# Rounding block-scaled weights on TensorE, and another order of TensorE's work in a cross-attention

## The diff under test

In L0x TensorE's instructions are ordered differently and 16 throwaway matmuls are added. Between the later stages there are fewer of them. For the weights, the host now lays each block's 32 elements apart, so that blocks stand side by side. ScalarE writes scaled absolute values in bfloat16, VectorE finds the block maxima by pairwise bfloat16 maxima, makes the rounding constant of each element in bfloat16 and adds it to the float32 weight in place. TensorE multiplies that sum by the identity and subtracts the constant with a negated identity in the same bank (`mx_round`), ScalarE copies the bank out as bfloat16, VectorE clips it (`mx_clip`), TensorE transposes 1024 columns at a time (`mx_turn`). GpSimd has no part in it any more.

```diff
-        FILL = {"L0x": 4, "L0F": 8, "L1": 7, "L1x": 5, "L2": 7, ...
+        FILL = {"L0x": 4, "L0F": 2, "L1": 0, "L1x": 3, "L2": 7, ...
-        FILL_DOWN = {"L1": 7, "L1x": 4, "L2": 0, "L3": 7}
+        FILL_DOWN = {"L1": 0, "L1x": 1, "L2": 0, "L3": 7}
...
 # TensorE, L0x
                 most(0, range(4))
                 w.wait_ge(*at("identR"))
-                warm(psum[2], FILL_MAXIMA["L0x"])
+                warm(psum[2], 6)
+                most(1, (0, 1))
+                warm(psum[2], 4)
+                most(1, (2,))
+                warm(psum[2], 3)
                 carry(0)
-                most(1, (0, 1))
-                most(1, (2,))
                 turn_max(0)
+                w.wait_ge(*at("l0xq", 3))
+                warm(psum[7], 2)
                 most(1, (3,))
                 less_high(0)
                 most(2, (0,))
+                warm(psum[7], 2)
                 scores(0, range(4))
+                warm(psum[2], 2)
+                most(2, (1,))
+                warm(psum[2], 1)
                 carry(1)
-                most(2, (1,))
                 turn_max(1)
                 most(2, (2,))
                 less_high(1)
                 most(2, (3,))
+                warm(psum[3], 2)
                 scores(1, (0, 1))
...
 # TensorE, the weights
+            def mx_round(j):
+                n, k0 = j // 2, 2 * (j % 2)
+                for k in (k0, k0 + 1):
+                    bk = take(MXP[j][k - k0], "mxv", j)
+                    c = mxw[n % 2][:, 512 * k:512 * k + 512]
+                    w.wait_ge(*at("mxs", j))
+                    w.wait_ge(*at("nidentb"))
+                    mm(bk[:, :], ident[:, :], mxraw[:, 2048 * n + 512 * k:2048 * n + 512 * k + 512], start=True)
+                    mm(bk[:, :], nidentb[:, :], c, stop=True).then_inc(*inc("mxP", j))
...
 # ScalarE: sizes, rounded values
+            def mx_sizes(n):
+                w.wait_ge(*at("load", "mxraw", n))
+                if n == 2:
+                    w.wait_ge(*at("mxTz", 1))
+                for half in range(2):
+                    o_ = 1024 * half
+                    e.activation(mxw[n % 2][:, o_:o_ + 1024], mxraw[:, 2048 * n + o_:2048 * n + o_ + 1024], ACT.Abs,
+                                 scale=2.0 ** 22 * (1 - 2.0 ** -9)).then_inc(*inc("mxA", n))
+
+            def mx_rounded(j):
+                n, k0 = j // 2, 2 * (j % 2)
+                w.wait_ge(*at("mxP", j))
+                for k in (k0, k0 + 1):
+                    e.copy(mxw[n % 2][:, 512 * k:512 * k + 512], psum[MXP[j][k - k0]][:, :]).then_inc(*inc("mxv", j))
...
 # ScalarE, order
             ready(ACT.Silu)
-            for i in range(2):
-                mx_weight(i)
+            mx_sizes(1)
+            mx_rounded(0)
             hT_copy("L0F")
...
 # VectorE, mx_blocks(n) and mx_clip(j)
+                e.tensor_tensor(most[:, :, 0:run], sizes[:, :, 0:run], sizes[:, :, run:2 * run], ALU.max).then_inc(*inc("mxm", n, 0))
+                for level in range(1, 5):
+                    run //= 2
+                    w.wait_ge(*at("mxm", n, level - 1))
+                    e.tensor_tensor(most[:, :, 0:run], most[:, :, 0:run], most[:, :, run:2 * run], ALU.max
+                                    ).then_inc(*inc("mxm", n, level))
...
+                e.tensor_tensor(c, c, cut(c0, groups).unsqueeze(2).broadcast_to([128, groups, 32, nb]), ALU.max
+                                ).then_inc(*inc("mxc", n))
+                w.wait_ge(*at("mxc", n))
+                for k in range(2):
+                    x_ = mxraw[:, 2048 * n + 1024 * k:2048 * n + 1024 * k + 1024]
+                    e.tensor_tensor(x_, x_, mxw[n % 2][:, 1024 * k:1024 * k + 1024], ALU.add).then_inc(*inc("mxs", 2 * n + k))
...
+                w.wait_ge(*at("mxv", j))
                 w.wait_ge(*at("mxb", n, 3))
+                e.tensor_tensor(v, v, hi, ALU.min).then_inc(*inc("mxu", "w", j))
+                w.wait_ge(*at("mxu", "w", j))
+                e.tensor_tensor(v, v, lo, ALU.max).then_inc(*inc("mxk", j))
...
 # VectorE, order
             mx_blocks(0)
-            for i in range(2):
-                mx_weight(i)
             l0x_out()
             norm("L0F", x[:, :], "x", "L0x")
-            for i in range(2, 4):
-                mx_weight(i)
+            mx_clip(0)
+            mx_blocks(1)
             gate(0, ("silu0", 0), ("gate0", 0, 1), 5, 512, ("gated0", 0))
-            mx_blocks(1)
             gate(1, ("silu0", 1), ("gate0", 1, 1), 7, 512, ("gated0", 1))
-            mx_weight(4)
+            mx_clip(1)
+            q8_weight(0)
             norm_sum("L1")
-            for i in range(5, 7):
-                mx_weight(i)
+            mx_clip(2)
             k_copy("L1", 2)
+            maxima("L1")
             mx_blocks(2)
-            maxima("L1")
-            q8_weight(0)
             conv_diagonal()
             normalise("L1")
...
-            for i in range(7, 9):
-                mx_weight(i)
+            mx_clip(3)
+            mx_clip(4)
             maxima("L1x")
...
-            mx_weight(9)
+            mx_clip(5)
             norm_sum("L1F")
             w.wait_ge(*at("norm", "L1F"))
             mx8(h[:, :], gq[:, 0:256], 8, ("h",), 0)
-            for i in range(10, 12):
-                mx_weight(i)
             for half in range(2):
                 gate(half, ("mxsilu", half), ("mxg", half, 1), 2 + 2 * half, 512, ("inter", half))
```

More of the change, by code:

```diff
@@ L9 @@
 I32 = mybir.dt.int32
+I16 = mybir.dt.int16
 U32 = mybir.dt.uint32
@@ L21 @@
 EXPONENT = 0x7F800000
+EXPONENT16 = 0x7F80
 EPS = 1e-5
@@ L27 @@
 MXH = 1024
-MXW = [(n, k) for n in range(3) for k in range(4)]
 TOGETHER = {
@@ L41 @@
     "pe_heads": ("qz", "kz", "vz", "pv", "oTz", "turned"),
[L42 removed]
+    "pe_mx": ("mxP", "mxTz", "hqTz", "mxg", "gqTz"),
     "pe_readout": ("x2s", "x2t", "x2o"),
@@ L216, in build @@
         mxl = sb("mxl", 96)
-        mxb = cut(sb("mxb", 192)[:, :], 3)
-        mxw = [sb(f"mxw{n}", 1024) for n in range(2)]
+        mxb = [cut(sb(f"mxb{n}", 256, BF)[:, :], 4) for n in range(2)]
+        mxw = [sb(f"mxw{n}", 2048, BF) for n in range(2)]
+        nidentb = sb("nidentb", 128, BF)
         ctxR = cut(w1[:, 1536:1792], 2)
-        mxq = [sb(f"mxq{n}", 512, BF) for n in range(2)]
         gated = sb("gated", 1024)
@@ L244, in build @@
         QBANK = [(0, slice(0, 256)), (1, slice(0, 256)), (7, slice(0, 256)), (7, slice(256, 512))]
[L246 to L252, removed]
+        MAXB = [(3, 4, 5, 6), (0, 1, 3, 0), (1, 0, 1, 0), (1, 0, 1, 0)]
+        MXP = [(1, 2), (0, 1), (1, 2), (4, 5), (2, 7), (6, 7)]
+        MXZ = [1, 0, 0, 0, 0, 7]
         DEPTH = {"L1": 16, "L1x": 16, "L2": 32, "L3": 18}
@@ L258, in build @@
         AFTER = {p: L for p, L in zip(STAGES, STAGES[1:])}
-        FILL = {"L0x": 4, "L0F": 8, "L1": 7, "L1x": 5, "L2": 7, "L2x": 1, "L2F": 1, "L3": 7, "L3q": 4, "L3x": 7, "L3F": 8}
+        FILL = {"L0x": 4, "L0F": 2, "L1": 0, "L1x": 3, "L2": 7, "L2x": 1, "L2F": 1, "L3": 7, "L3q": 4, "L3x": 7, "L3F": 8}
         FILL_MAXIMA = {"L0x": 6}
         FILL_EXP = 2
-        FILL_DOWN = {"L1": 7, "L1x": 4, "L2": 0, "L3": 7}
+        FILL_DOWN = {"L1": 0, "L1x": 1, "L2": 0, "L3": 7}
         def tensor_program(e, w):
@@ L584, in l1 @@
                 values("L1", take(3, "v", "L1"), l1qkv[:, :, 512:768], hT, 256)
-                mx_weight(4)
+                mx_turn(1)
                 seed("L1", (4, 1, 2, 3, 0))
@@ L588, in l1 @@
                 softmax_values("L1")
+                mx_round(3)
+                mx_turn(2)
                 down("L1", "l1o", [("oT", "L1", c) for c in range(2)], oT, l1o)
@@ L621, in l1x @@
                 project(bk, lambda dc, c: wqdT[:, dc, first(c):first(c) + 128], hT, False, L="L1x").then_inc(*inc("qz", "L1x"))
+                mx_turn(3)
                 seed("L1x")
@@ L624, in l1x @@
                 softmax_values("L1x")
+                mx_round(5)
                 q8_weight(1)
-                for i in range(7, 9):
-                    mx_weight(i)
+                mx_turn(4)
                 out_features("L1x", q8t, ("q8", "o"))
@@ L679, in l0f @@
                         i.then_inc(*inc("gate0", half, n))
-                for i in range(2, 4):
-                    mx_weight(i)
+                    if half == 0:
+                        mx_turn(0)
+                mx_round(1)
                 bk = residual("L0F", 3)
@@ L687, in l0f, with mx_turn @@
                 i.then_inc(*inc("down", "L0F"))
[L690 to L698, removed]
+            def mx_round(j):
[7 more added lines that the diff above has]
+                    mm(bk[:, :], nidentb[:, :], c, stop=True).then_inc(*inc("mxP", j))
+            def mx_turn(j):
+                n, k0 = j // 2, 2 * (j % 2)
+                bb = take(MXZ[j], "mxT", j)[:, :].bitcast(BF)
+                w.wait_ge(*at("mxk", j))
+                for k in (k0, k0 + 1):
+                    for q in range(4):
```

(115 more changed lines are left out.)

28 lines of the change are left out of this document (5 added, 23 removed).

## What the kernel has to compute

```python
def _L0_xattn_ref(target, source, target_mask, source_mask, Wq, bq, Wk, bk, Wv, bv):
    # 16 heads of 8 features; 256 target and 256 source places
    ...
    dot = jnp.einsum('bhdt,bhds->bhts', q, k) / math.sqrt(HEAD_DIM)
    mask = target_mask[:, :, :, None] * source_mask[:, :, None, :]
    dot = mask * dot - (1.0 - mask) * NEG
    amap = jax.nn.softmax(dot, axis=-1) * mask
    out = jnp.einsum('bhts,bhds->bhdt', amap, v)

def _quantize_elem(x, ebits, mfrac, max_norm):
    ax = jnp.abs(x)
    priv = jnp.floor(jnp.log2(jnp.where(ax == 0, 1.0, ax)))
    priv = jnp.maximum(priv, float(-2 ** (ebits - 1) + 2))
    scale = jnp.exp2(priv - mfrac)
    return jnp.clip(jnp.round(x / scale) * scale, -max_norm, max_norm)

def _quantize_mx(x, ebits, mfrac, emax_elem, max_norm):
    xb = x.reshape(shp[:-1] + (shp[-1] // 32, 32))
    amax = jnp.max(jnp.abs(xb), axis=-1, keepdims=True)
    sexp = jnp.floor(jnp.log2(jnp.where(amax == 0, 1.0, amax))) - emax_elem
    ...
    return _quantize_elem(xb / scale, ebits, mfrac, max_norm) * scale

# L1F: q_w = _quantize_mx(w, 2, 1.0, 2.0, 6.0) for w_gate, w_up (1024x256) and w_down (256x1024)
```

## The kernel as it stood

| what | before |
|---|---|
| time, median of 3 runs | 245.49 us (245.31 to 245.93) |
| profiled execution: time, span of its slowest core | 244.21 us, 242.4 us |
| busy: TensorE, VectorE, ScalarE, GpSimd | 214.3, 147.3, 70.2, 56.5 us |
| chain that ended last: TensorE, VectorE, issue, GpSimd | 59%, 16%, 12%, 6% |
| GpSimd: constant added (L1584), taken off (L1586) | 12 x 1746 ns, 12 x 1324 ns |
| VectorE maxima in L0x (L1196) | 16 x 688 ns |
| ScalarE exponentials in L0x (L969) | 16 x 600 ns |

### Its profile

One profiled execution on the slowest core, in us unless ns is written; L12 is line 12 of the kernel. 1 busy time (PEld: TensorE's weight loads), 2 busy tenths in 40 slices (PEclk: granted clock), 3 DMA queues, 4 the chain that ended last, 5 costly groups with the idle time before them and its releaser, 6 DMA issues.

```text
span 242.4 us, 4477 instructions; the slowest of 8 cores (239.8 to 242.4 us)
## 1 busy us (share of the span) xinstructions
PE 214.3 (88%) x1905; PEld 166.5 (69%) x1906; DVE 147.3 (61%) x294; ACT 70.2 (29%) x158; POOL 56.5 (23%) x59
## 2 busy tenths in 40 slices
PE   7987999998989798888248899988999999998985
PEld 4864654476958785784113589977999986784784
DVE  2377727966859965887999344543192646494511
ACT  2253542615322032263151203144211301161020
POOL 4010000456557300640471510000023500000000
PEclk9999755899999799999875999999999999999999
DMA  5999999569947000049200000070000000000000
GB/s 99 283 303 349 339 338 270 190 175 300 325 149 260 3 4 3 0 110 296 96 1 0 3 0 3 3 260 0 3 0 3 0 0 0 3 3 0 0 3 23
DMA packets 7402, 25.43 MB, mean 105 GB/s; under 512 B 1571, under 2 KB 4803, under 8 KB 5973
## 3 DMA queue, kind: packets, MB, share of 16 engines
q1 hardware_dynamic: 7382, 25.15, 33.2%
HBM read 24.99 MB, written 0.16 MB: 104 GB/s over the span
## 4 chain that ended last, share of the span: by engine, by line
PE 59%; DVE 16%; issue 12%; POOL 6%; ACT 3%; DMA 2%; SPq 0%; POOLq 0%; DVEq 0%
PE bank L270 58%; POOL mxw L1584 3%; POOL mxq L1586 2%; DMA w<-in_w 2%; DVE h L1148 2%; DVE mxw L1337 1%; POOL rstd L1579 1%; DVE ng L1196 1%; DVE mxw L1342 1%; DVE x L1316 1%; DVE mxb L1316 1%; ACT hT L908 1%; DVE mxw L1339 1%; DVE stats L1141 1%; PE bank L291 1%
## 5 line engine op out<-in xcount | busy, mean ns | idle before, releaser
L1584 POOL TENSOR_TENSOR mxw<-mxw 128x512 f32<-128x512 f32 x12 | 21.0, 1746 | 47.2 <-DVE mxw L1342 47.2
L1579 POOL TENSOR_TENSOR rstd<-mv,mhalf 128x1 f32<-128x1 f32 x12 | 6.6, 550 | 103.2 <-DVE mv L1144 103.2
L270 PE MATMUL bank<-identb 128*128 128x512 bf16 x103 | 27.2, 402 | 0.0
L270 PE MATMUL bank<-hT,w 128*128 128x128 f32 x172 | 22.4, 292 | 2.5 <-ACT hT L908 1.8
L270 PEld LDWEIGHTS bank<-hT,w 128*128 128x128 f32 x172 | 21.3, 205 | 3.9 <-issue 2.3
L270 PE MATMUL bank<-ident,ng 128*128 128x128 f32 (+1 forms) x192 | 20.4, 320 | 2.6 <-DVE ng L1228 1.5
L270 PEld LDWEIGHTS bank<-ident,ng 128*128 128x128 f32 (+1 forms) x192 | 17.7, 172 | 4.5 <-DVE ng L1228 1.7
L270 PEld LDWEIGHTS bank<-identb 128*128 128x128 bf16 x103 | 10.1, 104 | 11.1 <-issue 2.6
L908 ACT COPY hT<-bank 128x128 f32<-128x128 f32 x22 | 4.8, 270 | 40.2 <-PE bank L291 40.2
L1586 POOL TENSOR_TENSOR mxq<-mxw 128x512 bf16<-128x512 f32 x12 | 15.9, 1324 | 0.9
L979 ACT ACTIVATE E<-bank 128x512 f32<-128x512 f32 x16 | 9.6, 597 | 20.2 <-PE bank L270 20.2
(11 more groups left out here) (261 smaller groups left out, 424.4 us busy)
## 6 DMA issues: line engine op xcount, KB each, us to landing
w2f<-in_w2f SPq DMA_DIRECT2D x1, 4104.0 KB, 19.2
mxraw<-in_mx SPq DMA_DIRECT2D x3, 1024.0 KB, 18.7
w0f<-in_w0f SPq DMA_DIRECT2D x3, 1024.0 KB, 13.9
w<-in_t SPq DMA_DIRECT2D x3, 768.0 KB, 7.4
w<-in_w SPq DMA_DIRECT2D x1, 2048.0 KB, 29.3
w0f<-in_w2f SPq DMA_DIRECT2D x1, 2048.0 KB, 9.0
mxraw<-kernels SPq DMA_DIRECT2D x1, 2048.0 KB, 11.7
w<-in_w SPq DMA_DIRECT2D x4, 256.0 KB, 5.0
```

The source lines that it names most:

```text
L270: return e.matmul(out, lhsT, rhs, start=start, stop=stop, skip_group_check=True)
L1579: e.tensor_tensor(rstd[:, :], mv[:, 1:2], mhalf[:, :], ALU.pow).then_inc(*inc("rstd", L))
L1584: e.tensor_tensor(u, u, c, ALU.add).then_inc(*inc("mxp", *key))
```

## Expected

TensorE was taken to carry most of the chain of waits. Terms -2.5, +2.5, -2.3, -3.8 and -1 sum to -7.1 us, so 238.4 us from 245.49, range 233.5 to 243.5.

## Timing with the edit

Change in run time: +7.5%.

The changed kernel took 263.92 us (median, 262.84 to 264.40) where the kernel before took 245.42: a ratio of 1.0751 (95% interval 1.0711 to 1.0791). A decrease of 7.1 us was forecast.

A forecast was written before the change was run, and what follows sets the result against it.

The forecast's parts named there:

- at worst fall again in L0x: Slower case: half clock despite added matmuls costing 3.9 us, 16-bit work no faster; 247.3 us; slower by over 0.3%: chance 0.09.
- L0x, forecast -2.5: From 24 to 48 us: sixteen throwaway matmuls fill TensorE's waits for VectorE and keep its clock up; -2.5 us.
- L0F, forecast +2.5: ScalarE's hT copy waits behind more weight work, VectorE's clips and maxima precede the first gate, GpSimd no longer delays; +2.5 us.
- L1, forecast -2.3: Attention maxima no longer wait until 81.6 us behind the third weight's block maxima, scores being there from about 79.3; -2.3 us.
- TensorE's new products: Twelve float32 and twelve bfloat16 products, some 9 us, stand where TensorE waits for a norm or normalisation, mostly replacing fillers.
- L1F, forecast -3.8: The gate, held until 125.4 us by two chunks of weight work, has nothing ahead of it now; -3.8 us.
- The step on the wait: The gate waited until 125.4 us though silu and product were ready at 121.5; that wait goes.
- GpSimd's silence, forecast -1: GpSimd's 37 us fall away, and with them VectorE's slow operations beside it (1.67 us for 0.60); -1 us.
- The 16-bit operations: In the slower case, 16-bit maxima and clips run no faster per element than float32, the feed-forward stretch costing 5 us.

## Review

### Why the prediction was wrong

**The main cause of the 263.9 us is TensorE's granted clock.** Six cores fell to 0.8125 at 143 to 144 us and stayed there, but for one stretch of 3.4 us at 0.50, until the end. They took 259.5 to 261.0 us, while the two that kept their clock took 243.2 and 244.7 us. L2F, which the change leaves as it was, took 45.04 us on the fallen cores and 37.03 on the others. Mean clocks by core, in the execution whose profile is shown:

```profile
core 4: 261.0 us, clock 0.892
core 6: 243.2 us, clock 0.979
```

The prediction had no term for this. In it the clock could at worst fall again in L0x, from the full 2.4 GHz to the half of 1.2; nothing was set aside for a clock that falls where the kernel is unchanged. Nothing in the trace of the kernel before shows the level between them.

The Trainium skill, "TensorE: Matmul & The Clock Gate", Part 1, describes such a level: a peak-current limiter that takes a whole die to 13/16 of the clock. The level agrees with the 0.8125 of the records. The reach doesn't: cores 6 and 7 kept full clock while 4 and 5, of the same die, fell.

Whether the change brings the fall about is open. For it speaks that all five first executions of the changed kernel had it (four to six cores at 259.5 us or more in each), and none of the four of the kernel before (245.31 to 245.93 us). Against it speaks that the very same source had none in seventeen later executions on two chips, with the same full clock in L0x, and that the kernel before had two executions of 257.9 and 260.3 us in fifteen, with mean clocks down to 0.844 on the slow cores. These two have no trace, so whether they fell to 0.8125 isn't known; but a loss of 12 to 15 us comes without the change, and the change alone doesn't bring the fall. The chip of the first occasion isn't on record, so the chip, the moment and the change can't be told apart, and as no later run reproduced the fall, no edit could be tried against it.

**Where no core falls to 0.8125, the change still costs about 1%** (246.91 us against 245.33, and 247.64 against 244.81), against the 2.9% less that was forecast. The steps that failed here are the price of the new work in the stages around the weights (L0F too low, L1x at nothing) and a slower write in L1F that had no term. Term by term, by the medians of the cores without that fall:

- L0x, forecast -2.5: right in its mechanism, measured -4.55. The sixteen added throwaway matmuls hold the clock at 1.00 where it was 0.50 from 30 to 42 us, and the stage went from 36.94 to 32.39 us. With the old order and six of them back, the changed kernel took 251.53 us instead of 246.91 on the same chip. The new order without the added matmuls left the stage at 36.95 us, and the first seven alone let the clock fall and the kernel take 251.30 us. But with only this part changed and the weights rounded as before, the stage took 34.64 us, 2.3 less and about as forecast, as VectorE's weight chunks then held back the stage's output; with only the weights changed it took 36.89. The other 2.2 us need both, the clock and VectorE free of those chunks, and no term had that.
- L0F, forecast +2.5: right in kind, measured +4.34. Two absolute values of 1.05 us and two copies of 0.59 now stand ahead of ScalarE's hT copy, and VectorE clips (two operations of 0.69) and scales and rounds a weight of L1x (2.4 us) before it turns to L1's norm: the down products ended at about 69.7 us, and the norm's statistics began at 70.9. TensorE's rounding was counted too low as well, and not all of it stands in a wait. A chunk took 1.08 us (0.86 for the float32 product, 0.22 for the bfloat16 one), 13 us for twelve and not some 9, and two of them held up the down products, whose input VectorE had written by 64.65 us (core 6):

```profile
63.69 1.02 PE L267 MATMUL bank<-mxraw,ident 128*128 128x512 f32 x2
63.96 0.69 DVE L1396 TENSOR_TENSOR gated<-E,bank 128x512 f32<-128x512 f32 x1 [2.00 <-PE bank L267]
64.55 0.38 PE L267 MATMUL bank<-mxw,nidentb 128*128 128x512 bf16 x1
64.76 1.02 PE L267 MATMUL bank<-mxraw,ident 128*128 128x512 f32 x2
...
66.27 3.62 PE L267 MATMUL bank<-w0f,gated 128*128 128x256 f32 x16
```

- L1, forecast -2.3: measured -0.92. The attention maxima no longer wait for block maxima, but a rounding round of TensorE and a clip stand in the stage now. The maxima start 9.7 us after the norm's power on GpSimd (71.64 to 81.34) instead of 10.8 (70.76 to 81.51), and VectorE waits 3.2 us for the scores. Three of the eight cores before took 21.7 us in it and five 23.1, those that had 3.4 us at 0.50 at 81 us. All take 22.15 now, so against the former three it is 0.4 us longer and the gain is again one of clock.
- L1x, no term: measured +1.88. The forecast had TensorE's new products stand where it waits; here the work behind them stands in front of something. The rounding products end and ScalarE then has a copy of rounded values (1.07 us for two), the wpT copy (0.60) and a turned weight (1.04) ahead of the oT copy. Timeline of the changed kernel:

```profile
111.73 1.07 ACT L1061 CAST mxw<-bank 128x512 bf16<-128x512 f32 x2 [1.16 <-PE bank L267]
...
112.63 0.38 PE L563 MATMUL bank<-ident,q8t 128*128 128x128 f32 x2
112.69 0.60 ACT L1046 COPY wpT<-bank 128x512 f32<-128x512 f32 x1
...
113.16 1.04 ACT L1070 COPY mxT<-bank 128x1024 bf16<-128x1024 bf16 x1
...
114.07 0.42 ACT L1025 COPY oT<-bank 128x256 f32<-128x256 f32 x1
```

  The oT copy starts 1.44 us after its transposes did (112.63 to 114.07), where it was 0.42 us before (111.43 to 111.85).
- L1F, forecast -3.8: measured -0.73. The step on the wait was right: the first gate started 6.2 us after the norm's power on GpSimd (116.50 to 122.69) instead of 10.6 (114.71 to 125.33). Missed was one line of the diff, the last of the activations' rounding. The host lays blocks side by side now, so VectorE writes its bfloat16 result in steps of 8 or 16 elements: `dst.rearrange("p (k n) -> p n k", n=nb)` in place of a contiguous `d3`. It took 2.29 us twice and 1.29 us once where it took 0.69 and 0.43, 4.1 us more, all ahead of a transpose that TensorE waits for. With that output written contiguously and the float8 input read in the permuted order, the kernel took 243.49 us instead of 247.64, and 0.5% less than the kernel before; L1F then took 16.25 us, 5.4 less than before.
- GpSimd's silence, forecast -1: the slow operations are gone, and the term was too small. In the kernel before, two operations of VectorE on 8 and 16 columns took 1.24 and 1.22 us in L1F, each as GpSimd subtracted a rounding constant (from 116.57 and from 126.90 us). The same two take 0.17 now, which is 2.1 us of that stage, hidden in its -0.73 by the slower writes. Before and after:

```profile
116.64 1.24 DVE L1298 TENSOR_SCALAR mxl<-mxl 128x8 f32<-128x8 f32 x1
```

```profile
118.41 0.17 DVE L1336 TENSOR_SCALAR mxl<-mxl 128x8 f32<-128x8 f32 x1
```

- The 16-bit operations, which the forecast feared might be no faster than float32: VectorE's 16-bit clips took 0.69 us for 1024 elements, the time that 512 of float32 took, so that didn't come. The Trainium skill, "VectorE: DVE Perf Modes", in the perf-mode tier table, has 1224 ns for a bfloat16 tensor_tensor of 2048 elements; here that took 1218 ns, with a broadcast operand.

The medians of the stages add up to 0.0 us, and still the kernel is 1.6 to 2.8 us slower. The medians leave out what strikes a few cores in each stage. By the mean of the eight cores in the same two profiled executions L0x gives 4.6 us, L1 0.4 and L1F 0.6, while L0F costs 5.0, L1x 1.9 and L2 0.2, which comes to the 1.5 us by which the mean span grew. Over all executions, but for the two of 257.9 and 260.3 us, the mean core took 243.7 us instead of 241.4 on one chip and 243.6 instead of 241.6 on the other. What strikes single cores is the clock. Three cores of the profiled execution of 248.17 us:

```profile
core 2: 241.5 us, clock 0.979
core 3: 244.7 us, clock 0.965
...
core 5: 246.4 us, clock 0.958
```

Cores 3, 5 and 7 had a stretch of 3.4 us at 0.50 between 53 and 60 us, and their L0F took 23.2 to 23.3 us instead of 21.65; core 5 had another at 104 us and took 24.31 us instead of 22.72 in L1x. The same windows of core 5 and of core 2:

```profile
54.00:60.00 6.00, 5.01 (x30) 5.04 (x31) 5.18 (x13) 1.44 (x5) 0.00 (x0) 0.72 0.98 323
```

```profile
54.00:60.00 6.00, 5.71 (x54) 5.73 (x55) 5.73 (x13) 1.76 (x3) 0.00 (x0) 1.00 1.00 328
```

Ahead of it TensorE has little to do, in the wait for ScalarE: from ScalarE's value copy to the first product on hT it was busy for 2.8 of 5.2 us on core 5 (49.77 to 54.99). In the kernel before, which ran eight throwaway matmuls there to the changed one's two, it was 2.4 of 3.3 us (54.22 to 57.54, core 2). That alone doesn't decide, as core 2 of the changed kernel was busy for 2.8 of the same 5.2 us and kept its clock. No core of the kernel before fell to 0.50 at this place, nor any with L0x alone changed; in each kernel with the rest of the change one to five cores did. No run puts the six throwaway matmuls back, so whether they or the longer wait bring it about is open.

### What to carry to other kernels

Read every rearranged output in a diff as a change of cost: the price of a new layout falls on whoever writes it, and it was an unmoved operation on the chain, 3.3 times as long, that ate what the moved ones gave. When work moves from an idle engine (GpSimd) to busy ones, count each copy that now stands ahead of a copy that somebody waits for, in the engine's own order. And before a clock effect is laid to a change, the unchanged version has to run on the chip where the counter-example ran, more than once, with the clock of every core beside it.

### What the runs showed of the hardware

- A third level of TensorE's granted clock, 0.8125, beside 1.0 and 0.5. It lasted to the end of the kernel (about 117 us) on three pairs of cores at once, beginning at 143.4 to 144.1 us of each span. It also came for 3.5 to 3.7 us on one pair: cores 0 and 1 at 60 us with only L0x changed, and cores 2 and 3 at 67.5 us with the added throwaway matmuls taken out. In every trace it came to both cores of a pair (0 and 1, 2 and 3, 4 and 5), not to one alone.
- TensorE can be busy all the time and stay at 0.50: 6.00 of 6.00 us from 30 to 36 us and again from 36 to 42 in L0x of the kernel before, and the same with seven added throwaway matmuls. Sixteen, spread over the waits ahead of and inside that stretch, kept 1.00.
- A bfloat16 tensor_tensor on VectorE with an output in steps of 16 elements took 2.29 us for 128x512, contiguous 0.69, and contiguous with its float8 input read in steps 1.07.
- A VectorE operation on 8 columns took 1.24 us beside a GpSimd operation of 1.27 us and 0.17 us without one. Not every operation beside GpSimd is slow: a maximum of 256 columns at 115.87 us took 0.42 with GpSimd at work from 115.23 to 116.50.
